# The residual input of a fused convolution and Fourier block: added by GpSimd and VectorE, or by accumulating transfers

### Which function is being tuned?

```python
xr = jnp.einsum('bchw,oc->bohw', x, reduce_w) + reduce_b[:, None, None]
xr = lax.conv_general_dilated(xr, dw_w, (1, 1), 'SAME', feature_group_count=MID, ...)
xr = jax.nn.relu(...)                      # after the batch norm
fft_feat = jnp.fft.fft2(xr, norm='ortho')
...
out = jnp.fft.ifft2(out, norm='ortho').real
fwm = jnp.fft.ifft2(fft_feat * jnp.fft.fft2(gated)).real
fused = jnp.concatenate([out, fwm], axis=1)
y = jnp.einsum('bchw,oc->bohw', fused, post_w) + post_b[:, None, None] + x
```

### Which lines change?

`turned` and GpSimd's adds go. ScalarE writes the mirrored rows of E straight into the second half of the `xs` rows, once the store of two rounds earlier has landed. When the final sums are in the slot, ScalarE writes the own rows (slot and bias) into the first half of `xs`, and VectorE adds slot and bias to the mirrored rows only, after ScalarE's instruction on the same channels. `x` is no longer loaded ahead: GpSimd waits until the slot is emptied, and then issues transfers from HBM that add `x` onto `xs`. SyncE waits for these before it stores. In round 0 the last 64 elements are written by ScalarE ahead of the add. SyncE's queue keeps its order otherwise.

```diff
--- before.py
+++ after.py
@@ -215,7 +215,6 @@
         sq = half_sq[:].rearrange("p a b -> p (a b)")[:, 0:1024]
         im = sb("im", [P, CH])
 
-        turned = sb("turned", [P, 2, 2, CH // 2])
         attn = sb("attn", [P, CT, P])
         rdiag = sb("rdiag", [P, CT, P])
         cscale = rdiag
@@ -295,7 +294,7 @@
         f_high = sem("f_high")
         even_mm = sem("even_mm")
         even_out = sem("even_out")
-        even_in = [[sem(f"even_in{h}{k}") for k in range(2)] for h in range(2)]
+        own_out = sem("own_out")
         small = sem("small")
         nrm_ready = sem("nrm_ready")
         hid_ready = sem("hid_ready")
@@ -367,6 +366,15 @@
         RD_PER = 16 * NG // 2
 
 
+        def halves(t, b, i, half, own):
+
+            pairs = []
+            for first, row, n in ROW_BLOCKS[min(i, 1)]:
+                row = row + (4 if row < S // 2 else -4) * i
+                pairs.append((pixels(t, b, S * row, S * n)[:, 2 * half:2 * half + 2],
+                              own[:, 2 * half:2 * half + 2, first:first + S * n]))
+            return pairs
+
         @block.sync
         def _(sp):
             for dst, src in ((wr_raw, reduce_wt), (dw_sb[:], dw), (cv[:], channel), (po_b[:], bias_out),
@@ -383,20 +391,6 @@
                 sp.wait_ge(x_low, 2 * (k + 1) + 2 * NCH * b)
 
 
-            def halves(t, b, i, half, own):
-
-                pairs = []
-                for first, row, n in ROW_BLOCKS[min(i, 1)]:
-                    row = row + (4 if row < S // 2 else -4) * i
-                    pairs.append((pixels(t, b, S * row, S * n)[:, 2 * half:2 * half + 2],
-                                  own[:, 2 * half:2 * half + 2, first:first + S * n]))
-                return pairs
-
-            def load_res(b, k, half):
-                pairs = halves(x, b, k, half, xs[:, k % 2])
-                for src, dst in pairs:
-                    sp.dma_start(dst, src).then_inc(res_full[half][k % 2], 16)
-
             def write_rows(g, b, last):
 
                 sp.wait_ge(rows_staged, g + 1 + NG * b)
@@ -434,15 +428,6 @@
                         wait_x_split(k - 2, b + 1)
                         load_x(b + 1, k)
 
-                def residual(k):
-                    if not last:
-                        wait_x_split(NCH - 2 + k, b + 1)
-                    for half in range(2):
-                        load_res(b, k, half)
-
-                if last:
-                    for k in range(2):
-                        residual(k)
                 for g in range(NG):
                     write_rows(g, b, last)
                     if g == 5:
@@ -464,24 +449,14 @@
                 wait_written(WR_PER, b)
                 read_tiles(back, spectra, 0, back_full)
                 read_tiles(back, spectra, 1, back_full)
-                if not last:
-                    residual(0)
-                    residual(1)
-
                 for k in range(NCH):
                     if k + 2 < NG:
                         wait_filled(sp, ("D4", k), b, last)
                         read_tiles(back, spectra, k + 2, back_full)
                     for half in range(2):
-                        wait_emptied(sp, (f"P{half}", k), b, last)
+                        sp.wait_ge(res_full[half][k % 2], res_count(k, b))
                         for dst, src in halves(out, b, k, half, xs[:, k % 2]):
                             sp.dma_start(dst, src).then_inc(stored[half][k % 2], 16)
-
-                        n = 2 * k + half - 1
-                        if n >= 0 and n // 2 + 2 < NCH:
-                            kb, hb = n // 2, n % 2
-                            sp.wait_ge(stored[hb][kb % 2], stored_count(kb, b))
-                            load_res(b, kb + 2, hb)
                 for k in range(2):
 
                     for half in range(2):
@@ -506,18 +481,16 @@
             nc.gpsimd.memset(attn[:], 0.0).then_inc(cleared, 1)
             nc.gpsimd.memset(ones[:], 1.0).then_inc(cleared, 1)
 
-            def batch(b):
+            def batch(b, last):
                 for i in range(NCH):
-                    n = 3 if i == 0 else 4
                     for half in range(2):
-                        own = xs[:, i % 2, 2 * half:2 * half + 2, CH // 2:CH // 2 + S * n]
-                        pool.wait_ge(res_full[half][i % 2], res_count(i, b))
-                        pool.wait_ge(even_out, 2 * i + half + 1 + 2 * NCH * b)
-                        nc.gpsimd.tensor_tensor(own, own, turned[:, half, :, 0:S * n],
-                                                ALU.add).then_inc(even_in[half][i % 2], 1)
-
-            for b in range(B):
-                batch(b)
+                        wait_emptied(pool, (f"P{half}", i), b, last)
+                        for src, dst in halves(x, b, i, half, xs[:, i % 2]):
+                            pool.dma_start(dst, src, accum_op=ALU.add).then_inc(res_full[half][i % 2], 16)
+
+            for b in range(B - 1):
+                batch(b, False)
+            batch(B - 1, True)
 
 
         @block.tensor
@@ -829,11 +802,15 @@
                             a.then_inc(gexp_ready, 1)
                         if kind in ("E0", "E1"):
                             half, n = int(kind[1]), 3 if i == 0 else 4
+                            if u == ("E0", 0):
+                                act.wait_ge(x_low, 2 * NCH * min(b + 2, B))
                             act.wait_ge(even_mm, 2 * i + half + 1 + 2 * NCH * b)
-                            if i >= 1:
-                                act.wait_ge(even_in[half][(i - 1) % 2], (i - 1) // 2 + 1 + NCH // 2 * b)
+                            if i >= 2:
+                                act.wait_ge(stored[half][i % 2], stored_count(i - 2, b))
+                            elif b >= 1:
+                                act.wait_ge(stored[half][i % 2], stored_count(NCH - 2 + i, b - 1))
                             src = pslot[:, slot((f"P{half}", i), last), :].rearrange("p (m h w) -> p m h w", m=2, w=S)
-                            dst = turned[:, half].rearrange("p m (h w) -> p m h w", w=S)
+                            dst = xs[:, i % 2, 2 * half:2 * half + 2, CH // 2:CH].rearrange("p m (h w) -> p m h w", w=S)
                             nc.scalar.activation(dst[:, :, 0:n, 1:S], src[:, :, 3:(3 - n if n < 4 else None):-1, S - 1:0:-1], ACT.Copy)
                             nc.scalar.activation(dst[:, :, 0:n, 0], src[:, :, 3:(3 - n if n < 4 else None):-1, 0],
                                                  ACT.Copy).then_inc(even_out, 1)
@@ -922,7 +899,16 @@
                                 ACT.Copy, scale=gate[:, t:t + 1])
                         a.then_inc(f_high, 1)
                     else:
-                        p = 2 * i + int(kind[1])
+                        half = int(kind[1])
+                        p = 2 * i + half
+                        wait(u)
+                        for m in range(2):
+                            o = 2 * half + m
+                            if i == 0:
+                                nc.scalar.activation(xs[:, i % 2, o, CH - S:CH], pslot[:, k, CH * (m + 1) - S:CH * (m + 1)],
+                                                     ACT.Identity, bias=po_b[:, o:o + 1])
+                            nc.scalar.activation(xs[:, i % 2, o, 0:CH // 2], pslot[:, k, CH * m:CH * m + CH // 2],
+                                                 ACT.Identity, bias=po_b[:, o:o + 1]).then_inc(own_out, 1)
                         for j in range(MIDDLE):
                             if not last and p == relu_at[j]:
                                 relu(j, done_taps)
@@ -1174,15 +1160,15 @@
                     elif kind in ("P0", "P1"):
                         half = int(kind[1])
 
-                        dve.wait_ge(res_full[half][i % 2], res_count(i, b))
-                        dve.wait_ge(even_in[half][i % 2], i // 2 + 1 + NCH // 2 * b)
-                        wait(u)
+                        dve.wait_ge(even_out, 2 * i + half + 1 + 2 * NCH * b)
+                        n = S * (3 if i == 0 else 4)
                         for m in range(2):
                             o = 2 * half + m
+                            own = xs[:, i % 2, o, CH // 2:CH // 2 + n]
+                            dve.wait_ge(own_out, CT * (2 * i + half) + m + 1 + CT * 2 * NCH * b)
                             add = nc.vector.scalar_tensor_tensor(
-                                out=xs[:, i % 2, o, :], in0=pslot[:, k, CH * m:CH * (m + 1)],
-                                scalar=po_b[:, o:o + 1], in1=xs[:, i % 2, o, :],
-                                op0=ALU.add, op1=ALU.add)
+                                out=own, in0=pslot[:, k, CH * m + CH // 2:CH * m + CH // 2 + n],
+                                scalar=po_b[:, o:o + 1], in1=own, op0=ALU.add, op1=ALU.add)
                         add.then_inc(emptied[k], 1)
                         if not last:
                             p = 2 * i + half
@@ -1229,7 +1215,7 @@
         "signs": mirror_signs(),
```

(2 more changed lines are left out.)

### Where does the old version spend its time?

The page is one execution under the profiler, slowest core; times in us unless marked ns, Lnnn a source line. Parts: engine busy times, 40 slices in busy tenths (PEclk is TensorE's granted clock), DMA queues, the critical chain, the costliest instruction groups (busy, mean ns, idle before and its releaser), DMA issues.

```text
span 3568.6 us, 45781 instructions
## 1 busy us (share of the span) xinstructions
PE 3199.1 (90%) x17184; PEld 2352.7 (66%) x17184; DVE 2837.0 (79%) x3465; ACT 1919.3 (54%) x3091; POOL 434.3 (12%) x264
## 2 busy tenths in 40 slices
PE   5599998989989899899999989899898998989979
PEld 4357586675866758576575766758667585775848
DVE  6779787797877888787797877978779787788843
ACT  4555746556464563655546465564655646456452
POOL 0002020020201203011020200202012030110202
PEclk9799999999999999999999999999999999999989
DMA  4347566565665665656466565666556666565566
GB/s 143 98 161 225 189 196 199 166 207 193 201 194 172 211 203 183 218 179 202 162 222 191 190 198 167 214 194 206 188 172 204 207 191 196 176 202 188 189 184 200
DMA packets 539354, 676.37 MB, mean 190 GB/s; under 512 B 46944, under 2 KB 440320, under 8 KB 539136
## 3 DMA queue, kind: packets, MB, share of 16 engines
q1 hardware_dynamic: 539136, 673.46, 59.4%
HBM read 404.90 MB, written 268.44 MB: 189 GB/s over the span
## 4 chain that ended last, share of the span: by engine, by line
DVE 48%; PE 36%; ACT 9%; issue 6%; DMA 1%; SPq 0%; DVEq 0%; ACTq 0%
DVE xr L974 28%; PE pslot L531 24%; DVE xs L1182 8%; PE pgram L694 3%; PE pslot L574 2%; DVE fxl L961 2%; PE pslot L612 2%; ACT fxh L750 2%; DVE fxl L1168 2%; ACT xr L763 2%; PE pslot L680 2%; DVE Z L1117 2%; DVE Z L1115 2%; ACT padded L755 2%; PE pslot L727 1%
## 5 line engine op out<-in xcount | busy, mean ns | idle before, releaser
L974 DVE SCALAR_TENSOR_TENSOR xr<-padded,dw_sb,xr 128x1024 f32<-128x1024 f32 x1024 | 1447.5, 1463 | 1.5
L516 POOL TENSOR_TENSOR xs<-xs,turned 128x512 f32<-128x512 f32 (+1 forms) x256 | 433.1, 1692 | 3125.3 <-ACT turned L838 3099.8
L837 ACT ACTIVATE turned<-pslot 128x504 f32<-128x504 f32 (+1 forms) x256 | 148.2, 579 | 695.1 <-PE pslot L531 695.1
L1182 DVE SCALAR_TENSOR_TENSOR xs<-pslot,po_b,xs 128x512 f32<-128x512 f32 x512 | 358.6, 740 | 161.0 <-PE pslot L531 161.0
L961 DVE TENSOR_TENSOR fxl<-xs,fxh 128x1024 fp32r<-128x1024 f32 x256 | 306.0, 1218 | 213.3 <-ACT fxh L750 213.2
L750 ACT ACTIVATE fxh<-xs 128x1024 fp32r<-128x1024 f32 x256 | 267.6, 1057 | 362.4 <-PE pslot L531 361.0
L531 PE MATMUL pslot<-fxh,wrh 128*128 128x512 f32 x1024 | 421.9, 412 | 39.8 <-DVE fxl L961 39.4
L531 PE MATMUL pslot<-fxh,pwh 128*128 128x512 f32 x1024 | 425.9, 416 | 0.0
L531 PE MATMUL pslot<-fxl,pwh 128*128 128x512 f32 x1024 | 414.7, 405 | 0.0
L531 PE MATMUL pslot<-fxh,pwl 128*128 128x512 f32 x1024 | 412.6, 403 | 0.0
L531 PE MATMUL pslot<-fxl,wrh 128*128 128x512 f32 x1024 | 407.8, 398 | 0.0
(11 more groups left out here) (104 smaller groups left out, 5042.6 us busy)
## 6 DMA issues: line engine op xcount, KB each, us to landing
xs<-in_x SPq DMA_DIRECT2D x128, 1024.0 KB, 5.9
xs<-in_x SPq DMA_DIRECT2D x480, 256.0 KB, 3.9
out_y<-xs SPq DMA_DIRECT2D x480, 256.0 KB, 2.8
rows_to_columns<-staged SPq DMA_DIRECT2D x256, 256.0 KB, 3.8
cols<-rows_to_columns SPq DMA_DIRECT2D x128, 512.0 KB, 3.5
columns_to_rows<-staged SPq DMA_DIRECT2D x128, 512.0 KB, 3.0
pix<-columns_to_rows SPq DMA_DIRECT2D x128, 512.0 KB, 4.8
xs<-in_x SPq DMA_DIRECT2D x32, 192.0 KB, 4.8
```

The source lines that it names most:

```text
L516: nc.gpsimd.tensor_tensor(own, own, turned[:, half, :, 0:S * n], ALU.add).then_inc(even_in[half][i % 2], 1)
L837: nc.scalar.activation(dst[:, :, 0:n, 1:S], src[:, :, 3:(3 - n if n < 4 else None):-1, S - 1:0:-1], ACT.Copy)
L974: nc.vector.scalar_tensor_tensor(out=conv_out(t, j), in0=conv_view(t, j, tap), scalar=dw_sb[:, t, tap:tap + 1], in1=conv_out(t, j), op0=AL ...
L1182: add = nc.vector.scalar_tensor_tensor(out=xs[:, i % 2, o, :], in0=pslot[:, k, CH * m:CH * (m + 1)], scalar=po_b[:, o:o + 1], in1=xs[:, i ...
```

### How fast was the old version?

| | |
|---|---|
| time, median of 3 runs | 3568.39 us (3561.79 to 3573.65) |
| the profiled execution's own time | 3570.74 us |
| span of the profiled execution | 3568.6 us |
| TensorE matmul busy | 3199.1 us (90%) |
| VectorE busy | 2837.0 us (79%) |
| ScalarE busy | 1919.3 us (54%) |
| GpSimd busy | 434.3 us (12%) |
| DMA moved, on average | 190 GB/s |
| chain that ended last | VectorE 48%, TensorE 36%, ScalarE 9%, issue 6%, DMA 1% |

### What happened to the run time?

Run time went up by 42.5%.

The changed kernel takes 5076.35 us (5071.34 to 5081.69, 4 runs) against 3565.09 us (3556.88 to 3573.65, 4 runs) of the kernel before beside it: a ratio of 1.4245, 95% interval 1.4206 to 1.4285. That is 1511 us more, or 94 us for each of the 16 images.

The account below looks back on a forecast made before the run. VectorE paced the final sums at 10.80 us a round, with TensorE's 10.52 us the next floor. About 0.4 us won against 1.0 to 1.2 us lost, net 0.65 us over 128 rounds, 83 us, gave 3650 us, range 3525 to 3850.

Parts of the forecast that it names:

- That VectorE would stop being the limit of the final sums: Final sums: VectorE needs about 7.6 us a round, not 10.80; TensorE then limits, winning 40 to 60 us in all.
- The latency of the accumulate: Final sums: the two accumulating transfers of a half, issued by GpSimd after the sums, take 8 to 9 us.
- the read of the pix tile: Final sums: this read comes 2 to 3 us beyond its 5.2 us slack, costing 1.0 to 1.2 us a round.
- That reading twice would lift the DMA share toward 100%: Final sums: reading twice lifts the share of the DMA engines, already 74% busy, toward 100%; no time given.
- The other side: Final sums: accumulate within 6 us keeps pix read's slack, round 10.4 us, kernel near 3515 us; over 0.3% faster: 0.27.

### Why the prediction failed in its size

The prediction was 3650 us, 3525 to 3850; measured were 5076 us. That the kernel would get slower was right, but only the smaller part of the loss, at most 189 of 1511 us, came the way that was argued.

- **That VectorE would stop being the limit of the final sums.** True. Its busy time fell by 312 us, and the convolution's taps, slowed while GpSimd added beside them, went from 1463 to 1279 ns on average. But it was to be worth 40 to 60 us through shorter rounds, and that was not reached: with descriptor space for all transfers and the reads of the pix tiles moved ahead, VectorE is busy for 41 of 64 us of this stage where it was busy for 63.8, and yet the stage takes 91.5 us an image against 92.5 us (medians), some 16 us over 16 images. TensorE, busy 10.5 of 10.8 us a round before, left little to win, and ScalarE now waits for stores (264 us in all in that kernel).
- **The latency of the accumulate, put at 8 to 9 us for the two transfers of a half.** This is the step that failed. It was priced as a fixed delay of each half's x, with no term for how many transfers GpSimd can have under way, and so none for how many it gets through in a round. In the changed kernel they run one at a time: 515 of 544 begin after a gap of some 4 us that nothing visible ends, each 0.3 us after the one ahead of it has landed, 4.7 to 7.1 us apart. A round needs four and takes 20.6 us, against 10.8 us before. So there is no fixed latency: the queue falls further behind with each round, and the last transfers of an image start over 25 us after the last sums, where ScalarE stood idle for 26 us for the next x.
- **The main cause of the measured outcome** is the space of 1024 bytes that the program sets aside for the descriptors of GpSimd's transfers: it holds about one accumulating transfer. With this number alone set to 4096 the kernel takes 3756 us, which is 1320 of the 1511 us back, and with 2048 it takes 4022 us. The same transfers without the addition take 3648 us with 1024 bytes and 4337 us with 512 bytes, and then show the same gaps. The diff had the line with 1024 in it; the prediction passed over it.
- **That the read of the pix tile, which SyncE issues behind the late x, would cost about 1.1 us a round.** The mechanism was there, under the larger one. With 4096 bytes the two transfers of a half took 10.4 us from the adds to landed x, and the chain ran through the pix read; issuing that read one round earlier brought 3756 down to 3648 us, 108 us or 0.84 us a round. Plain loads by GpSimd, which land in 3.9 instead of 6.3 us, gave the same 3648 us with the read where it was. That 3756 lies within the range given means little, as it is another kernel's time.
- **That reading twice would lift the DMA share toward 100%.** True once the queue was free: 0.98 in 64 us of this stage with 4096 bytes, against 0.70 before. In the changed kernel itself it was 0.62 in the round of 20.6 us.
- **What was not in the sum:** the image's end. The next image's x is loaded into the buffer that the last store leaves, so the late x delays it: the stretch behind the last add grew from 32.0 to 57.4 us an image, and to 36 to 37 us with 4096 bytes. With plain loads issued by SyncE in the same place instead, it took 36.6 us in the median of the images and the kernel 3673 us, so without the addition and without GpSimd's queue the change is still 106 us slower than the kernel before, and some 74 of these lie there.
- **The other side (3515 us if x lands 6 us or less after the sums)** was not reached by any variant; plain loads by GpSimd and accumulating ones with 4096 bytes and the pix reads ahead both took 3648 us. Its figure also counts on a round of 10.4 us, where the row of the kernel before has TensorE busy for 10.52 us: by that row the gain is 0.28 us a round and the time some 3533 us.

### What carries over to other kernels?

Before moving work to transfers that GpSimd issues, count how many it must have under way at once, and look at the space for their descriptors: a gap of one landing time before each transfer, with no releaser, was its sign in this profile. A load that is moved behind the work that it used to run beside delays all that stands behind it in the queue: here the store, the pix read two rounds on and the next image's first load, for a gain on an engine (VectorE) whose neighbour (TensorE) was already busy for 10.52 of 10.80 us, 97%.

### What did the runs show of the hardware?

- The accumulating transfers left 3.6 times the packets of the plain ones (147968 against 41472 for the same bytes). One of 256 KB kept GpSimd busy for 1.2 us against 0.73 us where it went out by itself, and landed in 6.3 us with 4096 bytes against 3.9 us for a plain one with 1024. The DMA engines spent 24.4% of 3751 us on them, 915 us, against 11.3% of 3646 us, 412 us, which is 2.2 times. In the Trainium skill, Collectives: The Full Stack, section "The bandwidth ceiling: the fold count and why AG ≠ RS ≠ AR", the addition in a reduce-scatter is said to need two source reads and two read descriptors for each piece. That is another kind of transfer; the engine time and the packets here go the same way and are larger than two, and no run here counts descriptors.
- The space of 1024 bytes let one accumulating transfer be under way, 2048 bytes two and at times three, and 4096 bytes all four of a round; for plain transfers 512 bytes let one and 1024 bytes up to three. The Trainium skill, DMA: Bandwidth & Descriptors, section "SWDGE vs HWDGE vs iDMA", says that GpSimd's cores write these descriptors to rings in a reserved part of SBUF; the traces agree so far as setting another size for that space, and nothing else, moved the time from 5076 to 4022 and 3756 us.
- The granted TensorE clock followed the waits: 0.945 on average before, 0.825 after, 0.76 in the 20.6 us round, which mixes the two levels of 2.4 and 1.2 GHz. With the same matmuls TensorE's busy time rose from 3199 to 3425 us. The lower clock followed from the waits and did not make them: with 4096 bytes it is back at 0.932.
